# First layer of a four-layer graph network: x also loaded transposed, next scores ahead of this pass's context, first normalisation's weights applied in the transposed copy

## Time and profile before

| | us |
|---|---|
| median of 3 runs | 3229.61 |
| profiled execution | 3232.92 |
| its span | 3231.1 |
| PE busy | 2994.7 (93%) |
| DVE busy | 2371.3 (73%) |
| POOL busy | 1481.4 (46%) |
| ACT busy | 1179.7 (37%) |

### The profile page before, as it was taken

One profiled execution on the slowest core, in us unless ns is written; L12 is line 12 of the kernel. 1 busy time (PEld: TensorE's weight loads), 2 busy tenths in 40 slices (PEclk: granted clock), 3 DMA queues, 4 the chain that ended last, 5 costly groups with the idle time before them and its releaser, 6 DMA issues. The chain is left out here.

```text
span 3231.1 us, 58451 instructions
## 1 busy us (share of the span) xinstructions
PE 2994.7 (93%) x22272; PEld 2531.1 (78%) x22272; DVE 2371.3 (73%) x5327; ACT 1179.7 (37%) x2689; POOL 1481.4 (46%) x1239
## 2 busy tenths in 40 slices
PE   7998998999977999999999789999999979999998
PEld 6877887788866888888888668888888758887886
DVE  5877877877874766776667668888888857777776
ACT  2333434334432222222222234334444325444453
POOL 6766666666655655555555423222222212332323
PEclk9999999999988999999999989999999989999999
DMA  3101101101103100110011021011111011111111
GB/s 111 43 18 43 37 24 34 37 24 33 47 1 105 47 27 24 43 47 28 28 39 47 11 79 43 27 39 44 43 44 31 23 45 43 44 55 44 43 53 42
DMA packets 132087, 132.28 MB, mean 41 GB/s; under 512 B 56032, under 2 KB 131808, under 8 KB 131808
## 3 DMA queue, kind: packets, MB, share of 16 engines
q1 hardware_dynamic: 131808, 128.55, 13.1%
HBM read 78.19 MB, written 50.33 MB: 40 GB/s over the span
## 5 line engine op out<-in xcount | busy, mean ns | idle before, releaser
L1369 POOL TENSOR_TENSOR l_prob<-l_prob,l_mx 128x512 f32<-128x512 f32 x192 | 200.8, 1046 | 775.0 <-DVE l_mx L1206 775.0
L680 POOL TENSOR_TENSOR l_hlo<-l_hf,l_hhi 128x576 fp32r<-128x576 f32 (+1 forms) x192 | 261.7, 1387 | 366.7 <-DVE l_hhi L477 255.7
L490 DVE TENSOR_TENSOR l_val<-l_ring,l_vec 64x384 f32<-64x384 f32 x512 | 284.6, 556 | 120.2 <-PE l_ring L281 109.9
L281 PE MATMUL l_ring<-whi,l_hlo 128*128 128x384 f32 x1152 | 264.5, 338 | 7.9 <-POOL l_hlo L680 7.9
L281 PE MATMUL l_ring<-whi,l_hhi 128*128 128x384 f32 x1152 | 270.4, 343 | 0.9 <-POOL wlo L79 0.8
L281 PE MATMUL l_ring<-wlo,l_hhi 128*128 128x384 f32 x1152 | 263.8, 338 | 0.0
L294 PE MATMUL l_ctx<-l_val,l_dt 128*64 128x385 f32 (+1 forms) x768 | 222.8, 595 | 43.5 <-DVE l_dt L634 37.2
L960 PE MATMUL l_ring<-l_hhi,whi 128*128 128x512 f32 x576 | 235.1, 408 | 9.2 <-DVE l_hlo L1186 8.9
L960 PE MATMUL l_ring<-l_hhi,wlo 128*128 128x512 f32 x576 | 229.0, 398 | 0.0
L960 PE MATMUL l_ring<-l_hlo,whi 128*128 128x512 f32 x576 | 228.8, 397 | 0.0
L445 ACT ACTIVATE l_mt<-l_ring 128x512 f32<-128x512 f32 x192 | 115.2, 600 | 292.0 <-PE l_ring L345 292.0
(11 more groups left out here) (186 smaller groups left out, 7279.4 us busy)
## 6 DMA issues: line engine op xcount, KB each, us to landing
x<-l_za SPq DMA_DIRECT2D x24, 768.0 KB, 3.9
x<-l_zb SPq DMA_DIRECT2D x24, 768.0 KB, 3.5
l_xa<-x SPq DMA_DIRECT2D x32, 384.0 KB, 3.1
l_xb<-x SPq DMA_DIRECT2D x32, 384.0 KB, 3.2
l_xa<-x SPq DMA_DIRECT2D x16, 768.0 KB, 5.0
l_xb<-x SPq DMA_DIRECT2D x16, 768.0 KB, 6.5
out<-l_za SPq DMA_DIRECT2D x8, 768.0 KB, 3.5
out<-l_zb SPq DMA_DIRECT2D x8, 768.0 KB, 3.5
```

Source lines behind the costliest of these rows:

```text
L281: mm = nc.tensor.matmul(bank(k)[:, 0:D], hh[:, c, first:first + P], ww[:, c, :], start=(j == 0), stop=(j == len(terms) - 1))
L490: ins = nc.vector.tensor_tensor(out, bank(k)[half, 0:D], bias[half, :], ALU.add)
L680: nc.gpsimd.tensor_tensor(hlo[:, c, :], hf[:, c, :], hhi[:, c, :], ALU.subtract).then_inc(lo_done, 1)
L1369: nc.gpsimd.tensor_tensor(row, row, mx[:, c, ts, :].rearrange("p t h -> p (t h)").unsqueeze(2) .broadcast_to([P, 2 * HP, S]), ALU.subtract)\
```

```diff
+def first_pass(nc, sh, groups, xt_in, x_in, x_out, adjt_d, vec_d,row_d, col_d):
...
+    def from_x(n):
+        return n % 4 < 2
+    def group(n):
+        return 2 * (n // 4) + n % 2
...
+            for n in range(passes):
+                i, s = n // 4, n % 4
+                if s == 0 and i:
+                    store(2 * i - 1 - 2) if i > 1 else None
+                if s == 2 and i:
+                    store(2 * i - 2)
+                if n + 1 < passes and from_x(n + 1):
+                    sync.wait_ge(u_done, n + 1)
+                    sync.wait_ge(lo_done, KC * (n + 1))
+                    load_xt(group(n + 1))
+                if s < 2 and i + 1 < iters:
+                    sync.wait_ge(mask_done, group(n) + 1)
+                    load_adj(group(n) + 2)
+                if n == 1:
+                    load_weights(sh, sync, 5, 7)
+                if n == 2:
+                    load_weights(sh, sync, 7, 9)
+                    load_x(0)
+                if s % 2 and i:
+                    sync.wait_ge(x_used, 2 * i - 2 + s // 2 + 1)
+                    load_x(2 * i - 1 + s // 2)
+            store(groups - 3)
+            sync.wait_ge(x_used, groups - 1)
+            load_x(groups - 1)
+            store(groups - 2)
+            store(groups - 1)
+            for a in range(2):
+                sync.wait_ge(stored[a], 16 * iters)
...
+        @block.tensor
+        def _(pe):
+            def scores(n):
+                if from_x(n):
+                    pe.wait_ge(xt_loaded, 16 * (group(n) + 1))
+                else:
+                    pe.wait_ge(f_done, KC * (turned(n) + 1))
+                pe.wait_ge(e_done, n)
+                for t in range(T):
+                    for c in range(KC):
+                        for b in range(2):
+                            graph = slice((2 * t + b) * S, (2 * t + b + 1) * S)
+                            mm = nc.tensor.matmul(uu[S * b:S * b + S, t * S:(t + 1) * S], hf[:, c, graph],
+                                                  hf[:, c, graph], start=(c == 0), stop=(c == KC - 1))
+                mm.then_inc(u_done, 1)
...
+            def turn_rows(n, c, bank):
+                pe.wait_ge(z0_done, T * (n - 1))
+                for t in range(T):
+                    mm = nc.tensor.transpose(bank[:, t * P:(t + 1) * P], zh[:, t, c * P:(c + 1) * P], sh.ident[:, :])
+                mm.then_inc(t_done, 1)
+            def turn_e(n):
+                pe.wait_ge(e_done, n + 1)
+                pe.wait_ge(d_done, n)
+                for t in range(T):
+                    mm = nc.tensor.transpose(et[:, t * P:(t + 1) * P], e[:, t, :, :].rearrange("p b j -> p (b j)"),
+                                             sh.ident[:, :])
+                mm.then_inc(et_done, 1)
+            def context(n):
+                pe.wait_ge(d_done, n + 1)
+                pe.wait_ge(v_evac, NROW * (n + 1))
+                for t in range(T):
+                    pe.wait_ge(c_evac, max(T * n + t - 1, 0))
+                    for b in range(2):
+                        mm = nc.tensor.matmul(cbank[t % 2][S * b:S * b + S, 0:DV], dt_[:, 2 * t + b, :], val[:, 2 * t + b, :],
+                                              start=True, stop=True)
+                    mm.then_inc(c_done, 1)
+            def slot(n):
+                z_next = n + 1 < passes and not from_x(n + 1)
+                for k in range(2 * T):
+                    if n in (0, 2) and k % T == 0:
+                        pe.wait_ge(sh.w_ready, 3 * (n // 2) + k // T + 1)
+                    if k >= RING:
+                        pe.wait_ge(v_evac, NROW * n + k - RING + 1)
+                    elif k < 2 and not from_x(n):
+                        pe.wait_ge(f_done, KC * turned(n) + k + 2)
+                    else:
+                        pe.wait_ge(v_evac, NROW * n - T + k + 1 if n else 0)
+                    value(n, k)
+                turn_e(n)
+                if n in (0, 2):
+                    pe.wait_ge(sh.w_ready, 3 * (n // 2) + 3)
+                for k in (8, 9):
+                    pe.wait_ge(vd_evac, T * n + k - 2 * T + 1)
+                    value(n, k)
+                pe.wait_ge(vd_evac, T * n + 4)
+                if z_next:
+                    turn_rows(n + 1, 0, ring[3])
+                value(n, 10)
+                if z_next:
+                    for c in (1, 2):
+                        pe.wait_ge(v_evac, NROW * n + T + c)
+                        turn_rows(n + 1, c, ring[c - 1])
+                    pe.wait_ge(f_done, KC * turned(n + 1) + 1)
+                value(n, 11)
+                if n + 1 < passes:
+                    scores(n + 1)
+                context(n)
+        @block.scalar
+        def _(act):
+            def exponentials(n):
+                act.wait_ge(mx_done, n + 1)
+                act.wait_ge(et_done, n)
+                act.wait_ge(d_done, n)
+                act.wait_ge(v_ready, max(n - 1, 0))
+                for t in range(T):
+                    ins = nc.scalar.activation(e[:, t, :, :], uu[:, t * S:(t + 1) * S].unsqueeze(1).broadcast_to([P, 2, S]),
+                                               ACT.Exp, bias=NMX[:, t:t + 1], scale=scale, accum_out=ZS[n % 2][:, t:t + 1])
+                ins.then_inc(e_done, 1)
+            def apply(n):
+                act.wait_ge(ab_done, n + 1)
+                if from_x(n):
+                    act.wait_ge(t_done, KC * (2 * (n // 4) + n % 4))
+                    z = zh
+                else:
+                    act.wait_ge(stored[n % 2], 16 * (n // 4))
+                    z = zf[n % 2]
+                for t in range(T):
+                    nc.scalar.activation(z[:, t, :], craw[:, t, 0:D], ACT.Identity, scale=AA[:, t:t + 1],
+                                         bias=BB[:, t:t + 1]).then_inc(z0_done, 1)
+            def diagonal_values(n):
+                for t in range(T):
+                    act.wait_ge(v_done, NPROJ * n + T + t + 1)
+                    act.wait_ge(c_evac, T * n)
+                    nc.scalar.activation(vdiag[:, t, 0:D], ring[t][:, 0:D], ACT.Copy).then_inc(vd_evac, 1)
+            def rows(n):
+                act.wait_ge(u_done, n)
+                act.wait_ge(lo_done, KC * n)
+                for c, b in enumerate((3, 0, 1)):
+                    act.wait_ge(t_done, KC * turned(n) + c + 1)
+                    gain, shift = colvec[:, 0, c:c + 1], colvec[:, 1, c:c + 1]
+                    nc.scalar.activation(hf[:, c, R:RW], ring[b][:, 0:S], ACT.Relu, scale=gain, bias=shift)
+                    nc.scalar.activation(hf[:, c, 0:R], ring[b][:, :], ACT.Relu, scale=gain, bias=shift)\
+                        .then_inc(f_done, 1)
+            def high_parts(n):
+                if from_x(n):
+                    act.wait_ge(xt_loaded, 16 * (group(n) + 1))
+                else:
+                    act.wait_ge(f_done, KC * (turned(n) + 1))
+                act.wait_ge(v_done, NPROJ * n)
+                for c in range(KC):
+                    nc.scalar.activation(hhi[:, c, :], hf[:, c, :], ACT.Copy).then_inc(hi_done, 1)
...
+            for n in range(passes):
+                i, s = n // 4, n % 4
+                exponentials(n)
+                if n:
+                    apply(n - 1)
+                diagonal_values(n)
+                if n + 1 < passes:
+                    if not from_x(n + 1):
+                        rows(n + 1)
+                    high_parts(n + 1)
+                if i and s % 2:
+                    final_apply(2 * i - 2 + s // 2)
+            apply(passes - 1)
+            final_apply(groups - 2)
+            final_apply(groups - 1)
...
+            def context_out(n):
+                dve.wait_ge(z0_done, T * n)
+                for t in range(T):
+                    dve.wait_ge(c_done, T * n + t + 1)
+                    dve.wait_ge(vd_done, T * n + t + 1)
+                    nc.vector.scalar_tensor_tensor(craw[:, t, :], vdiag[:, t, :], DIAG[:, t:t + 1],
+                                                   cbank[t % 2][:, 0:DV], ALU.mult, ALU.add).then_inc(c_evac, 1)
+            def maxima(n):
+                dve.wait_ge(u_done, n + 1)
+                dve.wait_ge(e_done, n)
+                steps.after(nc.vector.tensor_reduce(NMX, uu[:, 0:T * S].rearrange("p (t j) -> p t j", t=T), AX.X, ALU.max))
+                nc.vector.tensor_scalar(NMX, NMX, -scale, None, ALU.mult).then_inc(mx_done, 1)
+            def variance(n):
+                dve.wait_ge(c_evac, T * (n + 1))
+                for t in range(T):
+                    ins = nc.vector.bn_stats(stats[:, t, :], craw[:, t, 0:D])
+                steps.after(ins)
+                nc.vector.scalar_tensor_tensor(DENS, ZS[n % 2], 0.5e-10, craw[:, :, DEN], ALU.mult, ALU.add)
+                for t in range(T):
+                    ins = nc.vector.bn_aggr(aggr[:, t, :], stats[:, t, :])
+                steps.after(ins)
+                steps.after(nc.vector.reciprocal(REC, DENS))
```

(96 more changed lines are left out.)

212 lines of the change are left out of this document (added).

## The result

The changed kernel takes 3088.59 us, the median of four runs (3087.28 to 3089.99), against 3230.65 us for the kernel before on the same chip. The span of the profiled execution went from 3231.1 to 3085.2 us.

What follows compares the result with a forecast made beforehand. PE was taken to bound the first layer. At most 109 us from transposes and waits, less 35 us for stalls and two groups finishing at the end, gave net 74 us: 3155 us, range 3122 to 3190.

Steps and rivals of the forecast that it cites:

- 35 us taken off for new stalls behind DVE: First layer: deduction from the gross gain for PE stalls behind DVE's chain and for two groups finishing at the end, 35 us.
- a chain of 26 to 27.5 us per pass: DVE from one context to the next: 21.5 to 23 us, plus 4.50 for context, near PE's own 26 to 27.5.
- The context taken as 4.50 us: PE's context product in each first-layer pass, put at 4.50 us and also added to DVE's chain.
- 109 us of gross gain from transposes and waits: PE, first layer: at most 16 x 4.5 us where the next pass reads x, plus 16 x 2.3 where z.
- from 5.0 to 4.5 us and from 3.1 to 2.3 us: Per-pass PE gain: of 5.0 us, 4.5 counted where the next pass reads x; of 3.1 us waits, 2.3 where z.
- Half of z's gain and shift leaves POOL, off the path: POOL in the first layer: half of this work goes, but off the path; no gain was given for it.
- The longer ending that was feared: Rival: waits of about 3.5 us per pass for DVE eat the gain, longer ending gives 3240 us; slower: 0.04.

## Why the prediction was wrong

The direction was right and the size was not: 74 us were forecast, 142 us came (3230.65 to 3088.59 us). The main cause of the 142 us is not on PE. It is the order of POOL's and DVE's queues: the old kernel with these orders alone (masks ahead of the gain and shift, the diagonal's bias in four parts, the diagonal and dt ahead of the last evacuations), and with PE's program and x's transposes as they were, took 3140.19 us, 91 us less. Putting PE's whole old order and x's transposes back into the changed kernel cost only 40 us (3129.10 us). 11 us lie between these two kernels: 8 us of it before the first context (it begins at 48.34 and 40.10 us), 5 us between the contexts, and 2 us back at the end. What shortened the start was not tried alone.

The mechanism: in two of every four passes of the old kernel POOL made masks, behind eight gain and shift instructions of about 1.07 us each. DVE's product for the diagonal of the attention needs the mask, or waited for the transposes of e (the exponentials), and so started together with POOL's next instruction, a bias of 3.2 us on 1536 elements a partition. It then took 3.2 to 3.5 us where it takes 0.44 us by itself. Behind it stood the evacuations of the PSUM banks that PE's transposes wait for, and dt, the masked e that the context reads, came last of all. In such passes PE waited up to 2.8 us for banks, in the others 0.7 us at most; over the layer it was 37 us for banks and 37 us for dt. And the waits lowered PE's clock to 1.2 GHz in the context that followed: this happened in 14 of the 15 passes with a long product and in 3 of the other 17. DVE's order alone, without POOL's, made the old kernel 7 us slower (3237.99 us against 3231.14 us), as the product still waited for the mask and met the bias. How the 91 us divide among the masks, the bias in four parts and DVE's order was not measured.

The Trainium skill (GPSIMD Engine Reference, Key points) says that GpSimd shares its SBUF interfaces with VectorE and contends with VectorE instructions that have two SBUF inputs. The product for the diagonal is one, and the traces agree: 3.48 us beside a single 3.21 us instruction, 0.53 us beside four of about 1 us.

Point by point:

- **35 us taken off for new stalls behind DVE: wrong, and the largest miss.** The sum gave DVE a chain of 26 to 27.5 us per pass, near PE's, with a diagonal of 3.48 us in it. That was a duration beside POOL, taken over into a schedule that ends the collision. In the changed kernel the diagonal takes 0.48 us in the mean, the instructions of the final sum 0.88 and 1.05 us in place of 1.15 and 1.64 us, and PE waits for DVE for 1.2 us in the whole layer. A pass takes 24.7 us there, under both estimates, and DVE is busy for 100 of every 120 us, which is 20.6 us of a pass.
- **The context taken as 4.50 us: mis-sized.** It is 3.1 us at full clock. The 1.4 us and more over it, in 17 of 32 passes, are 29 us that the sum did not have, though they were to be seen in the clock of 0.94 to 0.96. Filling the old kernel's waits with dummy transposes brought the contexts from 124.9 to 98.4 us and the kernel from 3230.21 to 3217.90 us.
- **109 us of gross gain from transposes and waits: about right, in part by luck, and credited to the wrong part.** With the 29 us of the clock it makes 138 us, and 135 us were measured between the first and the last context. The waits were taken from one pass with 3.1 us of them where the mean is 2.3 us, and were then cut, from 5.0 to 4.5 us and from 3.1 to 2.3 us, without a row for the size of the cut. And the forecast gave the gain to PE's new order. Undone alone in the changed kernel, scores ahead of context are worth 36 us (3124.31 us without), since they hide the last evacuation, and x's transposes 22 us (3110.95 us with them). The two overlap in the 40 us above.
- **"Half of z's gain and shift leaves POOL, off the path": right only for the new queue.** Put back as idle work in the changed kernel it cost 4 us (3092.54 us). Put back with the masks behind it, on the old orders of PE and DVE, it cost 33 us (3168.93 to 3202.32 us), 10 us of which are one late load of weights.
- **The start of the layer: missing.** The first context begins at 39.49 us in place of 50.66 us, 11 us. The longer ending that was feared cost 1.2 us.

What stays open: with the old queues of PE, DVE and POOL all put back the changed kernel took 3202.32 us, 29 us below the kernel before. By its trace 10 us of that lie before the first context and 23 us between the contexts, and the end gives 4 us back. Between the contexts it has 8 us less of waits for x, 16 us less of context time (7 long ones in place of 17), 12 us less of steady waits for banks and 3 us more for dt, and against these the 10 us for the late weights. Why the banks came earlier and the clock fell less often is open: the final sum of four tiles in one pass and ACT's copies were not put back.

## What to carry to other kernels

When PE waits for an evacuation, don't stop at the engine that the wait names: follow that engine's queue to what it did just before, and to what released that. Here three queues lay behind each other, and moving the masks on POOL and the diagonal and dt on DVE, and cutting one bias in four, was together worth 91 us with no work saved. A duration measured beside another engine's long instruction belongs to that overlap, so look for the shortest record of the same instruction before adding it to a new chain. And a slow PE instruction behind short waits should be held against the granted clock of its own microseconds, since the wait is then paid twice.

## What the runs showed that was not expected

- Adding 628 recorded dummy transposes (83.9 us of PE time) to the old kernel made it 12.3 us faster.
- DVE's new order alone made the old kernel slower by 7 us (3231.14 to 3237.99 us), while with POOL's masks early, DVE's old order and the one long bias cost 40 us (3129.10 to 3168.93 us): what an order on one engine is worth hangs on the queue behind it.
- A single wait of 1.3 us ahead of each context left the clock at 1.00 in all 32 passes, while three waits of 1.35, 0.50 and 1.22 us between the transposes and the context were followed by half the clock. In between it can go either way: in the changed kernel with the old queues of all three engines put back, waits of 0.60, 0.50 and 1.22 us stood ahead of a context of 3.17 us at 222 us and of one of 4.50 us at 445 us.
